# Convolution stage of a hybrid block: four of a group's eight GpSimd scatters move behind the square roots

**Trace summary.** One profiled execution on the slowest core, in us unless ns is written; L12 is line 12 of the kernel. 1 busy time (PEld: TensorE's weight loads), 2 busy tenths in 40 slices (PEclk: granted clock), 3 DMA queues, 4 the chain that ended last, 5 costly groups with the idle time before them and its releaser, 6 DMA issues. The chain is left out here.

```text
span 1049.2 us, 15702 instructions
## 1 busy us (share of the span) xinstructions
PE 795.2 (76%) x5264; PEld 624.2 (59%) x5264; DVE 638.9 (61%) x1543; ACT 303.2 (29%) x592; POOL 685.7 (65%) x539
## 2 busy tenths in 40 slices
PE   4777651699999994589766768777863299999993
PEld 3656441699999991244332424253431299999993
DVE  5677777366554542598877879786864145455541
ACT  2222110344443431222131313121121144444340
POOL 5246777278877763376687768767544557788774
PEclk9877555799999996688888697777766599999997
DMA  9994121244544436745270716262502225554434
GB/s 187 209 194 131 59 66 46 59 80 83 85 81 82 84 31 131 94 52 84 37 106 24 105 32 93 54 72 62 69 25 91 72 27 105 95 95 84 81 31 101
DMA packets 102257, 86.55 MB, mean 82 GB/s; under 512 B 8304, under 2 KB 85744, under 8 KB 102128
## 3 DMA queue, kind: packets, MB, share of 16 engines
q1 hardware_dynamic: 75056, 66.70, 32.9%
q0 software_dynamic: 27136, 19.02, 13.4%
HBM read 48.41 MB, written 39.39 MB: 84 GB/s over the span
## 5 line engine op out<-in xcount | busy, mean ns | idle before, releaser
L555 POOL DMA_INDIRECT resid<-yb,send_at x160 | 252.1, 1576 | 92.3 <-DVE yb L1070 50.5
L1385 PE MATMUL bank<-xbT_hi,w_lo 128*128 128x256 f32 x640 | 195.7, 306 | 5.3 <-DVE xbT_lo L1051 4.9
L1387 PE MATMUL bank<-xbT_hi,w_hi 128*128 128x256 f32 x640 | 182.2, 285 | 0.0
L1386 PE MATMUL bank<-xbT_lo,w_hi 128*128 128x256 f32 x640 | 182.2, 285 | 0.0
L1060 DVE TENSOR_TENSOR hid<-silu_g,bank 128x512 f32<-128x512 f32 x160 | 109.9, 687 | 94.0 <-PE bank L1387 66.5
L1188 DVE TENSOR_TENSOR arena_w<-taps,arena 128x2048 f32<-128x2048 f32 x64 | 153.5, 2402 | 16.4 <-PE bank L1527 10.5
L1410 PE MATMUL bank<-w_sb,hid 128*128 128x128 f32 x1280 | 155.6, 275 | 0.0
L1410 PEld LDWEIGHTS bank<-w_sb,hid 128*128 128x128 f32 x1280 | 149.8, 192 | 0.0
L731 ACT ACTIVATE silu_g<-bank 128x512 f32<-128x512 f32 x160 | 94.2, 589 | 178.3 <-PE bank L1387 178.1
L517 POOL DMA_INDIRECT slots<-xf,scatter_at x64 | 85.7, 1338 | 70.9 <-DVE scatter_at L1043 47.8
L1385 PEld LDWEIGHTS bank<-xbT_hi,w_lo 128*128 128x128 f32 x640 | 123.3, 193 | 7.9 <-DVE xbT_lo L1051 6.5
(11 more groups left out here) (171 smaller groups left out, 1222.5 us busy)
## 6 DMA issues: line engine op xcount, KB each, us to landing
taps<-ci_pad SPq DMA_DIRECT2D x56, 268.0 KB, 9.5
slots<-arena_w SPq DMA_DIRECT2D x16, 650.0 KB, 14.0
xb<-slots SPq DMA_DIRECT2D x16, 650.0 KB, 6.7
w_sb<-w12T SPq DMA_DIRECT2D x16, 512.0 KB, 3.9
w_sb<-w3T SPq DMA_DIRECT2D x16, 256.0 KB, 4.4
resid<-X SPq DMA_DIRECT2D x16, 256.0 KB, 2.3
resid<-yb,send_at POOLq DMA_INDIRECT x160, 3.3
taps<-ci_pad SPq DMA_DIRECT2D x8, 267.5 KB, 15.4
```

Of the source, the lines that this page charges most:

```text
L555: eng.indirect_dma_start(resid[r], bass.IndirectOffsetOnAxis(send_at[b][:, t:t + 1], 0), yb[b][:, t, :], None, compute_op=ALU.add).then_in ...
L1385: eng.matmul(to, ws[1], xs[0], start=True, stop=False)
L1386: eng.matmul(to, ws[0], xs[1], start=False, stop=False)
L1387: return eng.matmul(to, ws[0], xs[0], start=False, stop=True)
```

**Starting point.**

| what | value |
|---|---|
| median of 3 runs | 1050.64 us (1049.66 to 1051.97) |
| profiled execution, its own time | 1051.09 us |
| its span | 1049.2 us |
| PE busy | 795.2 us (76%) |
| DVE busy | 638.9 us (61%) |
| ACT busy | 303.2 us (29%) |
| POOL busy | 685.7 us (65%) |
| L1188 products, convolution (DVE) | 64 of 2402 ns |
| L517 scatters of xf / xf_twin, both MoEs (POOL) | 64 of 1338 ns / 64 of 1085 ns |

**Reference program.**

```python
# x is (2, 2048, 128); 16 heads of 8 channels, kernel size K = 31
x = x + attention(layernorm(x))
x = x + ffn(layernorm(x))
x = x + conv(layernorm(x))
x = x + ffn(layernorm(x))

def conv(z):
    avg = cumsum(z, axis=1) / arange(1, l + 1)
    pc = ci @ W_pe + b_pe                    # ci: avg by head
    dyn, gate = pc[..., :K], pc[..., K:]
    w = softmax(stt + sigmoid(gate) * dyn)   # zero where the tap lies before the start
    out = sum_k w[:, :, k] * padded[:, k:k + l, :]
    v = out @ W_fc.T + z
    return (v - mean(v)) / sqrt(var(v) + EPS) * gamma + beta

def ffn(x):
    xf = layernorm(x)
    top_v, top_i = top_k(xf @ router_w.T, 2)
    # each token goes to the slot of both its experts, if there is room; then silu(g) * u, w3,
    # and a weighted sum back to the token
```

**Change tried.** In the steps where groups g - 2 and g - 1 both exist and g is not the last, GpSimd issues scatters 0 to 3 of group g - 2 in front, as before, and the other four later: 4 and 5 after `add` 1 and `sub` 0 of group g + 1, 6 after `add` 2 and `sub` 1, 7 after `add` 3 and `sub` 2. That holds in steps 2 to 7. In the last step only the numbering of the rows and two scatters change places.

```diff
@@ GpSimd, the loop over g of the convolution
                 if old:
 
-                    scatter(*row(g - 2), 1, range(0, 3 if g == NG else 8))
+                    scatter(*row(g - 2), 1, range(0, 3 if g == NG else 4 if late else 8))
                 if late:
                     scale_shift("v", g - 1)
                 if g == NG:
@@
                 if late:
                     scale_shift("r", g - 1, 1)
+                    number_rows(*row(g - 1), 1)
                 if g == NG:
                     scatter(*row(g - 2), 1, range(6, 8))
-                if late:
-                    number_rows(*row(g - 1), 1)
                 if next_:
                     add(*row(g + 1), 1)
                     sub(*row(g + 1), 0)
+                if old and late and g < NG:
+                    scatter(*row(g - 2), 1, range(4, 6))
+                if next_:
                     add(*row(g + 1), 2)
                     sub(*row(g + 1), 1)
+                if old and late and g < NG:
+                    scatter(*row(g - 2), 1, range(6, 7))
+                if next_:
                     add(*row(g + 1), 3)
                     sub(*row(g + 1), 2)
+                if old and late and g < NG:
+                    scatter(*row(g - 2), 1, range(7, 8))
                 if next_:
                     sub(*row(g + 1), 3)
```

**Forecast.** GpSimd and VectorE were taken to bound each other in the convolution. Of 6.3 us idle about 5 return; with GpSimd's waits 1.5 us a step, 9 us over six steps: 1042 us, 8 in 10 between 1031 and 1052.

**After the run.** The edit saved 1.3% of the run time.

The changed kernel takes 1037.05 us (median of 4 runs, 1035.63 to 1039.75), against 1051.04 us (4 runs) of the kernel before: ratio 0.9871, 95% interval 0.9845 to 0.9897, 14 us less. The span of the profiled execution fell from 1049.2 to 1036.5 us. Of these 12.7 us the convolution gave 12.2: VectorE's last multiplication by gamma starts at 786.58 instead of 798.76 us.

What follows compares the result with a forecast made beforehand.

Steps and rivals of the forecast that it cites:

- GpSimd and VectorE bound each other, and VectorE's idle time is mostly the wait for norm v: Convolution: steps of about 48 us, either engine idle about 8; VectorE waits 43.0 us for norm v in six steps.
- the small shift of norm v: GpSimd, behind the earlier root of v: this shift may now be caught by VectorE's product at 617.56.
- Most of it returns as waits for GpSimd's additions: VectorE's maxima: sums late by about 3 us, then 1 to 2 more; about 5 of 6.3 us return.
- The rest comes out of GpSimd's waits: GpSimd: half a microsecond before the root of z and about one of the 2.4 us before the scatters.
- 1.5 us a step times six steps, 9 us: Convolution: 1.5 us gained in each of the six changed steps, 9 us in all, all on the path.
- A slower kernel, because scatters caught by products cost the softmax 7 to 8 us: Softmax: costs 7 to 8 us against 6.3 won, steps about 1 us longer, 1057 us; slower: chance 0.18.

**Why the forecast was right, and where it fell short.**

**Main cause.** The change gained 14 us (ratio 0.9871, 0.9845 to 0.9897) because the square root of norm v no longer stands behind eight scatters on GpSimd, but behind four, in six steps, and the four moved ones give most of that back in only five of them. Leaving out the four moved scatters in those five steps took the ratio from 0.9871 to 0.9656: 22.6 us, about 4.5 a step, is what they cost where they stand now. The other side is what these scatters cost in front of the root: the four full steps of the kernel before, counted between VectorE's multiplications by gamma, took 48.0 to 50.7 us, mean 48.9, those with the four scatters left out 43.1 on average, 5.8 us a step less. With them where they stand now the steps took 47.7 us, so the net gain is 1.2 us a step by the traces, and 1.6 by the timed run with only steps 2 to 6 changed (ratio 0.9926, 7.8 us). Step 7 keeps all of its own: with the change made there alone the kernel took 0.996 of its time before (0.9944 to 0.9975), and with all but that step changed it gained 5.8 us less than with the whole change (ratio 0.9926 against 0.9871).

**GpSimd and VectorE bound each other, and VectorE's idle time is mostly the wait for norm v: right.** Both idled more than the 8 us a step that the forecast gave: VectorE 10.6 and GpSimd 12.4 us a step, the mean of the four full steps. The wait for norm v fell from 43.0 to 11.9 us in 500 to 780 us. Not all of it went: 1.63 us are left in each full step, since the small shift of norm v now starts just after VectorE's product and lasts until that ends, 2.21 us instead of 0.20. The forecast had named this as possible. In step 7, the last with four scatters in front, the wait fell from 8.88 to 3.77 us.

**Most of it returns as waits for GpSimd's additions: right, and in the sizes given.** The forecast said 3 us ahead of one maximum and 1 to 2 ahead of the next; they are 2.92 (before 0.57) and 2.20 (before none), 4.5 us where it said about 5. In all, the waits for additions rose from 5.6 to 28.4 us. The Trainium skill, page "Perfetto Trace Analysis", section "Optimization Strategy", advises to find the gaps of the limiting engine and to let what ends them start sooner. This case's trace agrees for the gap itself (43.0 to 11.9 us) and adds that the same queue opened another (5.6 to 28.4 us).

**The rest comes out of GpSimd's waits: wrong in the detail.** In the step whose timelines are shown (VectorE's multiplication by gamma at 626.17 us before and 618.95 after) the wait before the root of z went from 0.5 to 0.19 us, but the one before the scatters, from which about 1 us was to come, is 2.38 us in the kernel after as in the one before: both engines came earlier by the same amount. Over the four full steps GpSimd's idle time did fall, by 9.2 us (49.8 to 40.6), but in other places, and 4.3 us of that went into longer work (busy 145.9, then 150.2). On VectorE the forecast left out a term. In that step 4.7 of the 6.3 us went and 4.5 came back, so the two waits that it weighed leave almost nothing there, and 3.1 us in the four full steps, of the 4.9 that these became shorter. The rest is what it did not name: VectorE's waits for TensorE ahead of products fell from 6.1 to 1.1 us, 3.3 of it in the one step of 50.7 us, where a product had waited 3.57. Its products fell from 76.9 to 74.3 us, since none starts behind an addition of GpSimd any more. Against these stand 3.5 us by which the negated means grew, and 0.9 us of other idle time. That 1.5 us a step came out nearly right is in that part luck.

**1.5 us a step times six steps, 9 us: the step that failed.** The size of 1.5 us held for steps 2 to 6 (7.8 us in five, 1.6 each). It was also put on step 7, and that was the mis-sized term: 1.5 us stood where 4.2 us (step 7 changed alone) and 5.8 us (the other five changed, against all six) were measured. The diff shows why: in step 7 `next_` is false, as there is no group left to prepare, so no addition and no subtraction stands behind the moved scatters. Five times 1.5 and once 5 would have been 12.5 us, 1038 us.

**A slower kernel, because scatters caught by products cost the softmax 7 to 8 us,** was the forecast's strongest rival. They were caught: two of the four took 2.88 and 2.85 us in the step just named. But VectorE's products hold something of GpSimd's in either order, a scatter, an addition or a root, and the kernel before paid for it too. The net price was 4.5 us a step.

**Could the gain be a better TensorE clock?** Not in the main. With step 7 changed alone the kernel gained, and by the wait for norm v, although 0.76 was the granted clock in three of its four full steps with eight scatters in front. After the change the full steps took 47.6 to 47.8 us at 0.78 and 0.79 as well as at 0.82. But steps with eight scatters in front differ more: in the kernel before 48.0 to 48.7 us at 0.79 to 0.82 and 50.7 at 0.76, and in the kernel with step 7 changed alone 50.2 to 50.6 us at 0.76 and 48.7 at 0.82. Without the one step of 50.7 us the others of the kernel before average 48.3, and the change gave 0.6 us a step instead of 1.2. So a part of the 1.6 us a step may be that such steps are at times lengthened, and less so with four scatters in front. No run here separates that part.

**Does the place of a late scatter matter?** With scatter 6 moved from ahead of the last addition to behind it, the kernel took 0.9873, the same. The wait for that addition fell from 2.20 to 1.16 us, and a new wait of 2.12 us came on VectorE for ScalarE, whose last exponential waits for the last subtraction. For this one scatter the place did not matter. That only the length of the string counts, wherever the scatters stand, is not shown beyond it.

**What to carry to other kernels.**

When work is only moved on an engine's queue, size two terms, how far what stood behind it comes forward, and how long what now stands behind it waits, and then count for each in how many iterations it occurs: in the first and last of a software pipeline one of the two can be missing, as here in step 7, and there the gain is whole. Read those edge iterations from the guards in the code before multiplying. And look for both terms by name in the trace after: here one wait fell by 31 us and another rose by 23, which the busy shares before and after (VectorE 61 and 62%, GpSimd 65 and 67%) don't tell.

**What the runs showed of the hardware.**

A GpSimd instruction that starts while VectorE runs one of its 128x2048 products takes longer if it is a scatter, a root, a shift, an addition or a subtraction. It ends behind that product by about its own usual time: in the changed kernel the scatters by 0.83 to 0.95 us, the small shift of norm v by 0.05 to 0.07. The numbering of rows (L528), which reads no tile, kept its 0.15 us under a product (at 623.40 us). In the changed kernel a scatter took 0.97 us, or 3.06 when it met the product of 609.62 to 611.90:

```profile
609.62 2.28 DVE L1195 TENSOR_TENSOR arena_w<-taps,arena 128x2048 f32<-128x2048 f32 x1
```

The root of norm z, 128x4, took 3.02 us, against 1.02 to 1.05 for the roots of r and v in the same step. By the Trainium skill, page "SBUF — State Buffer", section "SBUF: two separate sides", VectorE operations with two inputs in SBUF and GpSimd operations that read SBUF hold a shared pair of ports one after the other for the whole instruction. The durations of the roots and of the shift agree with that. The scatters were held like them. It also went the other way: in the kernel before a product that started at 639.93 us, just after an addition of 639.88 to 641.15, took 3.38 us instead of 2.29.

The same matmuls took different times within one kernel: the eight behind a product (L1527, after the change L1534) 1.94 or 1.07 us. The 32 of `mod_head` took 6.85 us in the kernel before, in the step in which VectorE waited 3.57 us for TensorE:

```profile
682.29 6.85 PE L1509 MATMUL bank<-mod_head,arena 128*128 128x16 f32 x32
689.07 1.94 PE L1527 MATMUL bank<-arena_w,pick 128*32 128x512 f32 x8
```

After the change, in the step from 615 us, the 32 took 3.64 us and the eight behind them 1.07:

```profile
624.92 3.64 PE L1516 MATMUL bank<-mod_head,arena 128*128 128x16 f32 x32
628.49 1.07 PE L1534 MATMUL bank<-arena_w,pick 128*32 128x512 f32 x8
```

The granted clock of the first stretch (682.29 to 689.07 us, before) is 0.50, which is the level of 1.2 GHz, that of the second (624.92 to 628.50 us, after) is 1.00, 2.4 GHz. The 40 matmuls took 4.1 us longer at the lower clock, enough for the 3.57 us of VectorE's wait in that one step. Both levels also occur after the change, where the eight matmuls of 637.47 us took 1.94 us at 0.50, but no product waited for them. Whether the change itself moves the clock is not shown.
